# Bias of v as a product, and v moved out of PSUM by ScalarE in place of VectorE

**Profile.** How to read it: one execution, slowest core, us unless ns; L and a number is a source line. 1 busy time by engine, 2 the same in 40 slices (tenths; PEclk the granted TensorE clock), 3 DMA queues, 4 the chain that set the end, 5 groups by cost and what they waited for, 6 DMA issues and landing times.

```text
span 574.4 us, 16084 instructions
## 1 busy us (share of the span) xinstructions
PE 505.4 (88%) x7018; PEld 440.8 (77%) x7018; DVE 438.4 (76%) x1077; ACT 230.6 (40%) x478; POOL 139.3 (24%) x115
## 2 busy tenths in 40 slices
PE   3978788899989998999989998999899999869857
PEld 3976677779877888778977887778887998658746
DVE  3767776878987898788877889779877886696753
ACT  1542345345532553346324562255424553442311
POOL 0057020433120704060302503070404322140010
PEclk9997989999999999999989999999989999987997
DMA  6910020011010200120010100020010001000000
GB/s 201 339 38 3 1 74 2 2 39 38 2 39 1 76 1 3 38 75 2 2 39 12 64 2 22 18 75 2 2 38 2 1 3 39 1 2 1 33 6 37
DMA packets 12637, 19.78 MB, mean 34 GB/s; under 512 B 3540, under 2 KB 3540, under 8 KB 12568
## 3 DMA queue, kind: packets, MB, share of 16 engines
q1 hardware_dynamic: 9384, 12.47, 6.5%
q10 hardware_dynamic: 3184, 6.29, 3.1%
HBM read 14.57 MB, written 4.19 MB: 33 GB/s over the span
## 4 chain that ended last, share of the span: by engine, by line
PE 64%; DVE 23%; ACT 7%; DMA 3%; issue 2%; SPq 0%; DVEq 0%
PE fill L976 37%; PE s_exp L1163 8%; PE o_ps L1104 4%; PE s_exp L1160 3%; PE o_ps L1111 3%; DVE top L905 3%; ACT prob L595 3%; DVE v_blk L729 3%; DVE half_vr L639 2%; DVE rden L851 2%; PE turn L1142 2%; DVE rstd L641 2%; DMA bcol<-in_L_xattn_bv_dram 2%; PE fill L1064 2%; DVE st L618 2%
## 5 line engine op out<-in xcount | busy, mean ns | idle before, releaser
L595 ACT ACTIVATE prob<-s_exp 128x1024 f32<-128x1024 f32 x64 | 65.8, 1029 | 193.5 <-PE s_exp L1163 193.5
L411 POOL TENSOR_TENSOR k_top<-qk,chan_mask 128x1024 fp32r<-128x1024 f32 x32 | 60.7, 1895 | 210.4 <-ACT qk L501 176.3
L905 DVE TENSOR_REDUCE top<-s_max 128x16 f32<-128x1024 f32 x64 | 77.9, 1216 | 18.0 <-PE s_max L1126 17.6
L1163 PE MATMUL s_exp<-qk_masked 64*128 64x128 f32 x1024 | 73.4, 284 | 0.0
L451 POOL TENSOR_TENSOR x_y<-x_y,bf_row 128x512 f32<-128x512 f32 x16 | 20.1, 1282 | 200.6 <-DVE x_y L805 200.6
L1163 PEld LDWEIGHTS s_exp<-qk_masked 64*128 64x128 f32 x1024 | 64.7, 194 | 0.0
L851 DVE RECIPROCAL rden<-o_ps 128x128 f32<-128x128 f32 x64 | 61.3, 958 | 3.7 <-PE o_ps L1111 1.7
L501 ACT ACTIVATE qk<-fill,bqk 128x256 f32<-128x256 f32 x64 | 28.5, 471 | 69.5 <-PE fill L976 69.5
L566 ACT ACTIVATE qk_masked<-qk,chan_mask 128x256 f32<-128x256 f32 x124 | 55.6, 500 | 0.0
L1104 PE MATMUL o_ps<-prob,ones 128*32 128x128 f32 x1024 | 41.7, 281 | 5.1 <-ACT prob L595 3.8
L1111 PE MATMUL o_ps<-prob,v_blk 128*32 128x64 f32 x2048 | 40.8, 220 | 0.0
(11 more groups left out here) (181 smaller groups left out, 1251.6 us busy)
## 6 DMA issues: line engine op xcount, KB each, us to landing
c_in<-in_ctx_dram SPq DMA_DIRECT2D x7, 512.0 KB, 3.6
x_in<-in_x_dram SPq DMA_DIRECT2D x7, 512.0 KB, 3.5
out_dram<-x_y SPq DMA_DIRECT2D x7, 512.0 KB, 2.8
qk<-in_L_xattn_Wk_dram ACTq DMA_DIRECT2D x1, 1024.0 KB, 5.5
qk_masked<-in_L_xattn_Wq_dram ACTq DMA_DIRECT2D x1, 1024.0 KB, 7.7
v_blk<-in_L_xattn_Wv_dram ACTq DMA_DIRECT2D x1, 1024.0 KB, 12.1
hT_xbo<-in_L_xattn_Wo_dram ACTq DMA_DIRECT2D x1, 1024.0 KB, 14.6
x_y<-in_L_ffn_W_dram ACTq DMA_DIRECT2D x1, 1024.0 KB, 19.0
```

The lines of the kernel that those rows point to most:

```text
L411: nc.gpsimd.tensor_tensor(k_top[b % 2][:], k_sb[par][:, :, toks].unsqueeze(2).broadcast_to([P, KC, M, S]), chan_mask[:].unsqueeze(1).unsqu ...
L595: nc.scalar.activation(prob[:].rearrange("p a b c n -> p (a b c n)"), s_exp[:].rearrange("p a b c n -> p (a b c n)"), ACT.Exp, scale=SCALE)\
L905: nc.vector.tensor_reduce(top[:, :, 0:2 * M], s_max[:].rearrange("p r k m s -> p r (k m) s"), AX.X, ALU.max)\
L1163: last = mm(s_exp[:, r, kbl, mp, :], k_chan[b % 2][rows, kb, 2 * mp:2 * mp + 2].rearrange("p m s -> p (m s)"), q_par[b % 2][rows, kb].rear ...
```

**Starting point.**

| what | value |
| --- | --- |
| time, median of 3 (573.62 to 576.66) | 573.83 us |
| the profiled execution's own time | 576.17 us |
| its span | 574.4 us |
| TensorE matmul busy | 505.4 us (88%) |
| VectorE busy | 438.4 us (76%) |
| ScalarE busy | 230.6 us (40%) |
| VectorE, v out of PSUM (L729), 64 instructions | 27.0 us, 422 ns each |
| chain that ended last: TensorE / VectorE / ScalarE | 64% / 23% / 7% |

**Computes.**

```python
x = x + xattn(layernorm(x), ctx, ctx)
x = x + ffn(layernorm(x))            # linear layer plus a routed low-rank part

def proj(x, W, bias):
    y = x @ W.T + bias               # v: the bias is added to every token's row
    return y.reshape(b, s, H, dk, M).transpose(0, 2, 1, 3, 4)
vh = interfere(proj(v, Wv, bv))      # 4x4 mixing of channels within a head
out = softmax(scores, axis=3) @ vh   # for each head and channel
```

**Change tried.** The bias of v, mixed over channels, is split into a high part (row 0) and a low part (row 32) of a tile that is otherwise zero; `part_rows` has ones in rows 0 and 32. One more float32r product of the two adds the bias to each v fill inside PSUM. ScalarE copies v from PSUM to `v_blk` in four pieces. At the start ScalarE makes the high parts and VectorE the low part. The tile `xa` moves into a free stretch of another tile.

```diff
-        bv_row = sb("bv_row", [P, DM])
+        bv_parts = sb("bv_parts", [P, DM], F32R)
+        part_rows = sb("part_rows", [P, P], F32R)
-        xa = sb("xa", [P, TT, NA])
+        xa = hT_xbo[:, 0, TT * 2 * NR:TT * (2 * NR + NA)].rearrange("p (j n) -> p j n", j=TT)
...
+            nc.gpsimd.memset(bv_parts[:].bitcast(F32), 0.0).then_inc(bv_zeroed, 1)
+            nc.gpsimd.memset(part_rows[:].bitcast(F32), 0.0).then_inc(bv_zeroed, 1)
...
(ScalarE)
+                            last = nc.scalar.activation(dst[:, 0:3:2, :, m2 * DK:(m2 + 1) * DK],
+                                                        bank[rows, cols].rearrange("p (w h d) -> p w h d", w=2, d=DK), ACT.Copy)
...
+                if name[0] == "v":
+                    if it is ZERO and j == 0:
+                        act.wait_ge(tiles_zeroed, 4)
+                    evac(it, name, v_evac(j))
...
+                elif name == "bv":
+                    act.wait_ge(fill_done, BEFORE.done(name))
+                    act.wait_ge(bv_zeroed, 2)
+                    for row in (0, 32):
+                        dst, src = v_order(bv_parts[row:row + 1, :], fill[row:row + 1, BEFORE.bank(name), :])
+                        for m2 in range(2):
+                            nc.scalar.activation(dst[m2], src[m2], ACT.Copy).then_inc(bv_hi, 1)
...
(VectorE)
-                            last = nc.vector.tensor_tensor(
-                                dst[:, 0:3:2, :, m2 * DK:(m2 + 1) * DK],
-                                bank[rows, cols].rearrange("p (w h d) -> p w h d", w=2, d=DK),
-                                bv_row[rows, cols].rearrange("p (w h d) -> p w h d", w=2, d=DK), ALU.add)
...
                 if name == "bv":
-                    dst, src = v_order(bv_row[:], fill[:, bank, :])
-                    nc.vector.tensor_copy(dst[0], src[0])
-                    nc.vector.tensor_copy(dst[1], src[1]).then_inc(bank_drained[bank], 1)
+                    dve.wait_ge(bv_hi, 4)
+                    dst, src = v_order(bv_parts[32:33, :], fill[32:33, bank, :])
+                    lo_part(dst[0], src[0], dst[0])
+                    lo_part(dst[1], src[1], dst[1]).then_inc(bank_drained[bank], 1)
...
(TensorE)
                     for c in range(KC):
-                        last = three(bank, lambda i_: cT[i_][:, c, tok], lambda j_: wT["v"][j_][:, c, :], c)
+                        three(bank, lambda i_: cT[i_][:, c, tok], lambda j_: wT["v"][j_][:, c, :], c, more=True)
+                    if it is ZERO and j == 0:
+                        needs_bias()
+                    last = mm(bank, part_rows[:], bv_parts[:], start=False, stop=True)
```

More of the change, by code:

```diff
@@ L285, in xattn_ffn @@
         weight_hi = sem("weight_hi")
+        bv_zeroed = sem("bv_zeroed")
+        rows_made = sem("rows_made")
+        bv_hi = sem("bv_hi")
         weight_done = sem("weight_done")
@@ L504, in qk_evac, with v_evac, body @@
                 return body
+            def v_evac(j):
+                def body(bank):
+                    for bl in range(2):
+                        rows = slice(bl * S, (bl + 1) * S)
+                        for m2 in range(2):
+                            cols = slice(m2 * (DM // 2), (m2 + 1) * (DM // 2))
+                            dst = v_blk[m2 * S:(m2 + 1) * S, 2 * j + bl].rearrange("p h (w c) -> p w h c", w=3)
+                            last = nc.scalar.activation(dst[:, 0:3:2, :, m2 * DK:(m2 + 1) * DK],
+                                                        bank[rows, cols].rearrange("p (w h d) -> p w h d", w=2, d=DK), ACT.Copy)
+                    return last
+                return body
             def do_fill(it, name):
@@ L508, in do_fill @@
                 tok = slice(j * P, (j + 1) * P)
-                if name[0] == "W":
+                if name[0] == "v":
+                    if it is ZERO and j == 0:
+                        act.wait_ge(tiles_zeroed, 4)
+                    evac(it, name, v_evac(j))
+                elif name[0] == "W":
                     act.wait_ge(fill_done, it.done(name))
@@ L719, in mask_qk @@
                     .then_inc(masked, 1)
[L721 to L728, removed]
-                            last = nc.vector.tensor_tensor(
-                                dst[:, 0:3:2, :, m2 * DK:(m2 + 1) * DK],
-                                bank[rows, cols].rearrange("p (w h d) -> p w h d", w=2, d=DK),
-                                bv_row[rows, cols].rearrange("p (w h d) -> p w h d", w=2, d=DK), ALU.add)
-                    return last
-                return body
             def route(n):
@@ L769, in do_fill @@
             def do_fill(it, name):
-                if name[0] in "kq" or name in ("bq", "ag"):
+                if name[0] in "kq" or name in ("bq", "ag", "v0", "v1"):
                     return
@@ L810, in do_fill @@
                 elif name == "xa":
-                    nc.vector.tensor_copy(xa[:], fill[:, bank, 0:TT * NA].rearrange("p (j n) -> p j n", j=TT))\
+                    nc.vector.tensor_copy(xa, fill[:, bank, 0:TT * NA].rearrange("p (j n) -> p j n", j=TT))\
                         .then_inc(bank_drained[bank], 1)
@@ L816, in do_fill @@
                     add_out(j, fill[:, bank, :]).then_inc(bank_drained[bank], 1)
+            dve.wait_ge(bv_zeroed, 2)
+            for row in (0, 32):
+                nc.vector.memset(part_rows[row:row + 1, :].bitcast(F32), 1.0).then_inc(rows_made, 1)
             for m2 in range(2):
@@ L1002, in needs, with needs_bias @@
                         pe.wait_ge(bank_drained[it.bank(n_)], it.drained(n_))
+                def needs_bias():
+                    pe.wait_ge(rows_made, 2)
+                    pe.wait_ge(bank_drained[BEFORE.bank("bv")], BEFORE.drained("bv"))
                 if name == "bq":
```

**Forecast.** TensorE was taken to bound the kernel where the change acts; 4.2 (products) + 1.0 (eviction) + 0.7 (start) - 1.7 (last group) = 4.2 us, less about 1 us for uncertain gaps, gave 3.2 us more: 577.0 us, range 573.8 to 580.0 us.

**Outcome.** Slower: a run takes 1.0% more time than it did.

The changed kernel takes 580.25 us (median of 4, 579.94 to 581.93) against 573.89 us before (median of 4): the ratio is 1.0104, 95% interval 1.0072 to 1.0135, so about 6 us more. The profiled execution of the changed kernel took 580.12 us.

What follows compares the result with a forecast made beforehand.

Steps and rivals of the forecast that it cites:

- the start: Start: VectorE waits for four ScalarE bias copies, about 1.9 us later against 1.25 us idle before its mask: 0.7 us more.
- The products: The 16 v fills: one more 512-column product each, 0.25 us apiece, all on the path; 4.2 us more with the first group.
- The eviction: Emptying v from PSUM in each group: no shorter on ScalarE, 0.15 us more per group, 1 us in all.
- The last group: Last group: ScalarE can evict v1 during VectorE's layer norm, so TensorE goes on earlier: 1.7 us less.
- The 27 us off VectorE: VectorE's 27 us of lost work lie mostly where it waits for TensorE, and bring nothing.
- The first group: First group: a later exp and a freed VectorE cancel, with a net loss or gain under 1 us.
- uncertain gaps: Gaps, place not given, that the longer products cover: about 1 us taken off the sum.

**Why the direction was right and the size was not.**

The kernel is slower by 1.04% (about 6 us); 3.2 us were forecast, with 577.0 us as the time and 580.0 us as the upper bound; the median came out at 580.25 us. The direction was right; the forecast was about half of the measured loss. That the direction was right is in part luck: it was forecast from the sixteen products, but these (+0.61%) and what the move to ScalarE gave back (-0.70%) about cancel, and what is left is a late start that the forecast had at 0.7 us.

**The main cause is the start, and this is the step that failed.** The prediction said that the bias parts make VectorE 1.9 us later, against 1.25 us of idle time, so 0.7 us in all. Measured from the end of the low part of the first transposed activations (VectorE's last work ahead of the bias) to the first maximum, the start is 7.3 us longer (21.82 against 14.54 us). The delay itself was 2.6 us, so 0.7 us were missed there. The larger miss is what the idle time kept apart. In the kernel before, VectorE's eight weight copies end at 40.65 us and GpSimd takes up its masks and its zeroing at 41.76 us. Put back by the bias, the copies run beside GpSimd and take 7.29 us in place of 1.56 us. With GpSimd made to wait for them, the ratio to the kernel before fell from 1.0104 to 1.0031, the copies took 1.50 us and the start was 5.0 us shorter; 2.3 us of the 7.3 stayed. With the copies alone made late in the old kernel, they took 7.18 us and the ratio was 1.0100. Both ways round, the collision of VectorE's copies with GpSimd's instructions is the main cause of the loss.

The Trainium skill, page SBUF — State Buffer, section Who interferes with whom, says that the pair of SBUF ports which VectorE's copies and GpSimd share is an exclusive lock, held for a whole instruction, so that the other engine "fully blocks". The trace agrees: a copy lasted 2.76 us beside a zeroing of 2.78 us, and 0.28 us (median) without GpSimd.

**The products: sized about right.** The prediction said 4.2 us for sixteen products, all on the path. With the products left out, the kernel was 0.61% faster, about 3.5 us, though the two intervals touch at their ends; and the unit behind a v1 fill was 0.22 to 0.24 us shorter in every ordinary group.

**The eviction: wrong sign.** The prediction said that emptying v takes ScalarE 0.15 us more per group than VectorE, 1 us in all (eight times 0.15 us is 1.2 us). ScalarE takes 1.55 us for four pieces, VectorE 1.74 us, and so an ordinary group grows by 0.2 to 0.3 us although its two products take 0.47 us. The estimate came from ScalarE instructions of 128x256 (0.42 us each) and a guess about strides; the 64x256 pieces took 0.38 us each.

**The last group: right.** The prediction said 1.7 us less, since v is emptied during the layer norm. With v moved by VectorE again, the unit in question was 1.76 us longer (12.27 against 10.51 us).

**The 27 us off VectorE: nearly right.** The prediction said that they bring nothing in ordinary groups; the run with v moved by VectorE was about 0.2 us slower per ordinary group, the shorter eviction.

**The first group: about right.** The prediction took a later start and a freed VectorE to cancel within 1 us. The first group is 3.5 us shorter in the changed trace, but 2.6 us of that lie in its first, fifth and sixth units, whose times go with the clock that TensorE was granted (last section). The rest lies in the second and third units, 0.95 us shorter together; in the kernels with v moved by VectorE the second unit does not get shorter by more than 0.2 us.

The ledger of ratios: +1.00% for late copies alone, +0.61% for the products, -0.70% for the move, sum +0.91%, against +1.04% measured; each term is uncertain by about 0.3%, and the first is from the old kernel. The prediction also took off 1 us for "uncertain gaps", for which no run shows a reason. What stays open is why the start is still 2.3 us longer with the collision taken away: the bias parts now come ahead of the copies, and GpSimd's mask of q comes behind them, and no run separates the two.

**What to carry to other kernels.**

Before work is added ahead of an engine's queue, ask what the idle time behind it keeps apart: 1.25 us of slack was not only a budget of 1.25 us, it held two engines off each other, and overrunning it by 1.3 us made eight copies 5.7 us longer. In this kernel VectorE's copies from SBUF to SBUF belong where GpSimd is idle; with the order left as it was, one wait on GpSimd was worth about 4.2 us. To judge a move between engines, split the trace by a marker that comes once per unit: totals of busy time showed the intended shift, and only the split showed that the loss was in the first 10% of the run. Before a stretch's difference is put down to the change, compare the granted clock in it.

**What the runs showed of the hardware.**

GpSimd is held up by VectorE too. With GpSimd made to wait until the copies were done, its mask of q began 0.17 us after VectorE's mask of k, which reads two tensors from SBUF, and took 2.55 us, against 1.04 us in the kernel before. Each of VectorE's eight copies could get in only around GpSimd's instructions: four instructions of GpSimd, 6.9 us long in all, stretched eight copies from 1.56 us to 7.29 us.

A ScalarE instruction on one partition took no less time than one on 128: the copies of the bias, 1x256 in a permuted order, took 0.66 us (median), and those of v's weights, 128x256 in the same order, 0.63 to 0.66 us in this trace.

TensorE's granted clock differs from trace to trace where the engine has just idled, and can pass for an effect of a change. In the last group, behind the layer norm and 3 us (511 to 514 us) in which TensorE was busy for 0.66 us, the kernel before had the lower clock, 1.2 GHz, shown as 0.50 (column PEclk of the view by windows; the columns before it are busy time of TensorE, weight loads, VectorE, ScalarE, GpSimd):

```profile
514.00:517.40 3.40, 3.40 (x55) 2.84 (x56) 2.76 (x5) 1.09 (x2) 0.00 (x0) 0.50 0.02 5
```

and the changed kernel, in the same place, behind 0.79 us of work in 3 us (518 to 521 us), had the higher clock, 2.4 GHz, for a part of the time:

```profile
521.00:524.00 3.00, 3.00 (x58) 2.52 (x57) 2.11 (x4) 2.06 (x4) 0.00 (x0) 0.65 0.03 5
```

The fifth unit there is 1.86 us shorter in the changed kernel (7.68 against 9.54 us). But the old kernel with only its copies moved, whose code there is the same as before, had it at 7.38 us, and the unit behind it, 0.71 us shorter in the changed kernel, 0.64 us shorter too; so these 2.6 us of the last group's 3.8 can't be put down to the change. What is left for it: 1.76 us less in the fourth unit and 0.5 us more in the second.

The first group shows the same. Its fifth and sixth units together took 14.7 us in the kernel before, in the one with the wait and in the one without products, where the granted clock of the fifth was 0.81 on average, and 13.2 us in the changed kernel, in the one with v moved by VectorE and in the old one with late copies, where it was 1.00: twelve products in the fifth unit took 2.76 us (kernel before) and 1.67 us (changed kernel). The kernel without products starts as late as the changed one, and still had the lower clock; so a late start alone does not win these 1.5 us. The first unit, 1.1 us shorter in the changed kernel, goes the same way: 8.0 and 8.2 us at a mean of 0.70 and 0.72, and 8.9 to 9.2 us at 0.60 to 0.64.
